# Flamingo-style two-layer block, one core: a new place in the step for the fourth gate product, half the context transform, the latents and the last transposes

### Which function is being tuned?

```python
def block(x, ctx, ...):                                   # x, ctx: (8, 128, 512) f32
    # 1: autocorrelation attention, 8 heads, over ctx
    corr = ifft(fft(q) * conj(fft(k))).real               # q = layernorm(x), k = v = ctx
    w, idx = top_k(corr, 9); w = softmax(w)
    x = x + tanh(g_xattn[0]) * sum_i(w_i * v[min(idx_i + pos, 127)])
    # 2: sparse ffn: one of 32 hidden units per block, 56 blocks
    xf = layernorm(x)
    inter = xf @ c1_w.T @ c2_w.T                          # gate, rank 16, 1792 wide
    idx = argmax over each block of 32 of inter
    x = x + tanh(g_ffn[0]) * (relu(w1[idx] . xf) @ w2t[idx])
    # 3: latent attention, 16 heads of 32
    C_q, C_kv = layernorm(x) @ Wq_d, ctx @ Wkv_d
    attn = softmax((C_q @ W_qk) . C_kv / sqrt(32))
    x = x + tanh(g_xattn[1]) * (attn @ (C_kv @ Wv_u))
    # 4: per-head ffn on permuted columns
    t = layernorm(x)[:, perm] -> 16 heads of 32 -> up (128) -> gelu -> down
    x = x + tanh(g_ffn[1]) * t[:, unperm]
```

### What does the change do?

On TensorE, result_T(1) of a sequence moves from the end of its step to the next step, behind ffn_T; the second product of the context transform moves behind the transposes of attention_T; the latents move behind the first hidden chunk; the fourth gate product moves behind the second ffn_out. ScalarE's result(1) moves along, behind its ffn_T, and VectorE's masked_hidden(0) goes ahead of keys_low.

```diff
@@ scalar, step
                 if b:
                     ffn_T(sb_)
+                if t >= 3:
+                    result(1, t - 3, False)
                 if b:
                     gate_high(sb_)
...
                     result(0, sc, not a)
                 if not a:
                     gelu(0, 0, 2)
-                if c:
-                    result(1, sc, not a)
                 if not a:
+                    result(1, sc, True)
                     gelu(0, 2, 4)
@@ tensor
-            def context_coefficients(s):
+            def context_coefficients(s, js=(0, 1)):
...
-                for j in range(2):
+                for j in js:
@@ tensor, step
                 if b:
                     ffn_T(sb_)
+                if t >= 3:
+                    result_T(1, t - 3)
                 if a and t != 1:
-                    context_coefficients(sa)
+                    context_coefficients(sa, (0,) if c else (0, 1))
                 if b:
                     gate_1(sb_)
                 if c:
                     attention_T(sc)
+                if a and c:
+                    context_coefficients(sa, (1,))
                 if b:
                     gate_2(0, sb_)
+                    hidden(0, sb_)
                 if c:
                     latents(sc)
                 if b:
-                    hidden(0, sb_)
                     gate_2(1, sb_)
...
                     hidden_T(1, sb_)
-                    gate_2(3, sb_)
                 if a:
                     weights_T(sa)
                 if b:
                     ffn_out(1, sb_)
+                    gate_2(3, sb_)
...
                     head_up(0)
-                if c:
                     result_T(1, sc)
@@ vector, step
                     mask(0, sb_)
+                if b:
+                    masked_hidden(0, sb_)
                 if c:
                     keys_low(sc)
-                if b:
-                    masked_hidden(0, sb_)
```

### What does the profiler show before the change?

How to read it: one execution, slowest core, us unless ns; L and a number is a source line. 1 busy time by engine, 2 the same in 40 slices (tenths; PEclk the granted TensorE clock), 3 DMA queues, 4 the chain that set the end, 5 groups by cost and what they waited for, 6 DMA issues and landing times.

```text
span 435.0 us, 7334 instructions
## 1 busy us (share of the span) xinstructions
PE 393.0 (90%) x2643; PEld 280.1 (64%) x2643; DVE 325.5 (75%) x728; ACT 212.6 (49%) x589; POOL 73.6 (17%) x99
## 2 busy tenths in 40 slices
PE   6987979999999899989998999899989898989872
PEld 3435756777678666866786768766876687655441
DVE  3857995998689868986898789978997694645511
ACT  5637331755274616561747163816471445486430
POOL 1276464000110011001100110011000410100333
PEclk9899999999999999999999999999999999999995
DMA  8865300020002000200120011001000580101341
GB/s 275 298 193 192 118 2 25 2 73 2 28 22 73 2 24 26 73 1 14 36 74 0 2 50 62 14 0 50 22 5 27 146 312 0 31 21 38 91 163 48
DMA packets 19107, 28.65 MB, mean 66 GB/s; under 512 B 1664, under 2 KB 10880, under 8 KB 19072
## 3 DMA queue, kind: packets, MB, share of 16 engines
q1 hardware_dynamic: 9552, 17.50, 12.3%
q0 software_dynamic: 1552, 6.42, 4.3%
q10 hardware_dynamic: 7968, 4.26, 3.4%
HBM read 22.02 MB, written 6.29 MB: 65 GB/s over the span
## 4 chain that ended last, share of the span: by engine, by line
PE 45%; DVE 34%; ACT 9%; issue 7%; POOL 3%; DMA 1%; ACTq 0%; DVEq 0%; SPq 0%; POOLq 0%
PE bank L829 9%; PE bank L713 7%; PE bank L776 6%; PE bank L809 6%; DVE nsmax L1227 4%; PE bank L771 3%; DVE eq L1191 2%; DVE work L1122 2%; PE bank L931 2%; PE bank L735 2%; DVE bmax L1189 2%; DVE work L1134 2%; POOL rstd L427 2%; DVE ffn L1206 2%; PE bank L901 2%
## 5 line engine op out<-in xcount | busy, mean ns | idle before, releaser
L587 ACT ACTIVATE probs_all<-bank,nsmax 128x128 f32<-128x128 f32 x128 | 45.1, 390 | 27.0 <-DVE nsmax L1227 27.0
L425 POOL TENSOR_TENSOR vare<-mv,eps 128x1 f32<-128x1 f32 x32 | 6.0, 189 | 297.9 <-DVE mv L1111 297.9
L550 ACT ACTIVATE hT_hi<-bank 128x512 fp32r<-128x512 f32 (+1 forms) x32 | 17.4, 544 | 76.6 <-PE bank L713 76.6
L829 PE MATMUL bank<-w_hi,hT_hi 128*128 128x512 f32 x112 | 35.7, 435 | 1.5 <-ACT hT_hi L550 1.2
L809 PE MATMUL bank<-w_hi,x1T_hi 128*128 128x512 f32 (+1 forms) x128 | 34.1, 388 | 0.8 <-issue 0.5
L829 PE MATMUL bank<-w_hi,hT_lo 128*128 128x512 f32 x112 | 32.1, 402 | 0.9 <-DVE hT_lo L1266 0.3
L809 PE MATMUL bank<-w_hi,x1T_lo 128*128 128x512 f32 (+1 forms) x128 | 31.3, 366 | 0.0
L829 PE MATMUL bank<-w_lo,hT_hi 128*128 128x512 f32 x112 | 31.3, 395 | 0.0
L809 PE MATMUL bank<-w_lo,x1T_hi 128*128 128x512 f32 (+1 forms) x128 | 31.3, 366 | 0.0
L776 PE MATMUL bank<-work,inv 128*128 128x512 f32 x64 | 29.0, 596 | 1.6 <-DVE work L1160 1.6
L713 PE MATMUL bank<-ident,probs_all 128*128 128x128 f32 x192 | 28.0, 274 | 1.7 <-ACT probs_all L587 0.9
(11 more groups left out here) (155 smaller groups left out, 880.3 us busy)
## 6 DMA issues: line engine op xcount, KB each, us to landing
probs_all<-in_w SPq DMA_DIRECT2D x8, 512.0 KB, 4.0
scratch<-probs_all ACTq DMA_DIRECT2D x14, 256.0 KB, 2.3
ctx_in<-in_ctx SPq DMA_DIRECT2D x8, 256.0 KB, 3.1
x_and_x<-in_x SPq DMA_DIRECT2D x8, 256.0 KB, 3.8
q_and_va<-in_ctx_t SPq DMA_DIRECT2D x8, 256.0 KB, 2.6
x_and_x2n<-in_w SPq DMA_DIRECT2D x3, 512.0 KB, 5.6
q_and_va<-in_w SPq DMA_DIRECT2D x3, 512.0 KB, 3.7
probs_all<-in_c2r SPq DMA_DIRECT2D x2, 448.0 KB, 7.9
```

The source lines that it names most:

```text
L550: act.activation(hT_hi[:, 0:n], bank[4][:, 0:n], ACT.Copy).then_inc(b_hT.sem, 1)
L587: e = act.activation(pr[:, k % 2, r, :], score_bank(k, s)[:, r * P:(r + 1) * P], ACT.Exp, bias=nsmax[:, r, k:k + 1], accum_out=sums[:, r, ...
L829: m = pe.matmul(bank[7][:], x[:, k * P:(k + 1) * P], w[:, k0 // P + k, :], start=q == 0 and j == 0, stop=q == nq - 1 and j == len(passes) - 1)
```

### How long did it take before?

| what | us |
|---|---|
| three runs | 434.91, 435.10, 435.49 |
| profiled execution, its own time | 436.85 |
| its span in the trace | 435.0 |
| TensorE busy | 393.0 (90%) |
| VectorE busy | 325.5 (75%) |
| ScalarE busy | 212.6 (49%) |
| chain that ended last, TensorE / VectorE / ScalarE | 45% / 34% / 9% |
| one steady step (result_T(1) to the next, 206.53 to 251.12) | 44.59 |
| in it, from start to start on TensorE: transposes of four blocks | 0.44 |
| both products of the context transform | 1.72 |
| first gate product | 0.43 |
| latents | 1.00 |
| first hidden chunk | 2.91 |

### Did it help?

New time over old: 1.0151, so slower.

The changed kernel took 442.7 us (median of four runs, 438.92 to 443.48) against 435.0 us; the ratio over all their runs, which is not the quotient of the two medians, is 1.0151 with a 95% interval of 1.0117 to 1.0184. The profiled execution took 443.48 us, with a span of 441.7 us. The forecast was 436.4 us.

A forecast was written before the change was run, and what follows sets the result against it. TensorE and VectorE were taken to hand the limit to each other, with the front of the step deciding. Six steps at about +0.25 us, less some 0.2 in the last: 435.1 + 1.3 = 436.4 us, range 433.2 to 437.9.

The forecast's parts named there:

- TensorE's wait of 1.11 us ahead of the fourth gate product: Steady step, TensorE waiting for VectorE's second mask: moving the product takes the wait from the queue, not from the step.
- 0.2 for the product: Second ffn_out of a full step: the moved fourth gate product, about 0.2 us, now follows in series.
- 0.14 of slack: Second ffn_out's last four products: hT_lo ends at 234.95, they began at 235.09, so at most 0.14 us is won.
- the chain behind them makes the correlation products 0.2 us late: Front of a full step: transposes through latents, copies and keys_low put correlation products at about 217.0, against 216.84.
- Plus 0.25 us in each of six full steps, 1.5 us: Per full step: 0.2 late, minus 0.14 slack, plus 0.2 gate product, about +0.25 us; times six 1.5 us.
- the last step returns 0.2 us: Step without a next batch: may return some 0.2 us, since its first hidden chunk starts earlier.
- The way to the other side, 433.0 us,: Full steps: first mask 0.35 us earlier and cheaper latents move the whole VectorE run up, six times 0.35, giving 433.0 us.

### Why was the prediction wrong?

The main cause of the measured 442.7 against 435.0 us is one step that the prediction didn't look at. In step t = 1, which has no sublayer 3 yet, the fourth gate product, behind the second ffn_out, starts VectorE's last mask 1.0 us later. Two of its operations are then held up behind GpSimd's weight splits, which write the low parts of weights (2.18 and 2.07 us, where one was, at 2.10 us). TensorE idles 3.38 instead of 1.09 us ahead of the mixing products, the last ones of sublayer 1, and in the profiled execution its clock falls to 1.2 GHz and these take 6.77 instead of 3.70 us. Two of the other three executions look the same by their time and mean clock; the third, 438.92 us at 0.994, looks as if its clock had held. In the profiled execution step 1 is 5.6 us of the 8.3 us that the steps lost; the six full steps are 1.4 and the last step 1.3, and the span's end came out 1.6 us shorter by the clock. With the gate product put back in that step alone the kernel took 437.59 us, and the step its length of before; with that move alone made in the kernel before, 440.29 us against 435.87. With GpSimd's splits held back until the mask was done, the two operations took 0.29 and 0.42 us and the step its length of before. With products whose results nobody reads put into TensorE's wait, the clock held and the mixing products took 3.70 us.

- *TensorE's wait of 1.11 us ahead of the fourth gate product is VectorE's lateness and would come back at the last products of the second ffn_out.* Right: they waited 0.59 us for hT_lo. With the gate product's move alone a full step was 0.08 us longer, where 0.2 for the product less 0.14 of slack, 0.06 us, was forecast.
- *The attention's transposes can't start before x2n, the input of sublayer 3, is normalised, and the chain behind them makes the correlation products 0.2 us late.* The mechanism was right: they came 0.15 us later after x2n (7.56 us against 7.41). With the latents ahead of the first hidden chunk again they came 0.06 us later (7.47), and a full step got 0.10 us shorter.
- *Plus 0.25 us in each of six full steps, 1.5 us.* Measured 0.24 us, 1.4 us: the 0.15 us above, and 0.1 us behind the correlation products.
- *The sum is six full steps, and the last step returns 0.2 us.* This is the step that failed. Step 1 has the moved gate product too and stood in the sum with nothing: it was 5.5 us longer, told from its third mask on, 2.4 us by the wait and 3.1 us by the clock. In it GpSimd splits weights, which it doesn't in the full steps, and TensorE has no attention work to fill a wait with. The last step had the wrong sign. Its first hidden chunk did start 1.0 us earlier, as forecast, but the step lost 1.3 us: in the kernel before, ScalarE was busy with context copies until it took the latents in a full step, but idle ahead of them in the last one, so there the latents' place behind the hidden chunk counted in full and made VectorE wait 1.01 us for the keys. With the latents ahead again it took 36.31 us, against 36.26 before and 37.53 after.
- *The way to the other side, 433.0 us,* rested on an earlier first mask; the mask did start earlier (2.39 us after x2n's normalisation began, against 2.78), but VectorE then waited 0.51 us for the keys.

That the operations with two SBUF inputs are the ones held up fits the Trainium skill, "SBUF — State Buffer", section "SBUF: two separate sides": VectorE and GpSimd share a port pair as an exclusive lock, and a VectorE operation with two SBUF inputs blocks until a GpSimd operation that reads SBUF and started first ends. The trace agrees: of the mask's operations the first with two SBUF inputs (key) took 2.18 us beside GpSimd and 0.29 us with the splits held back, while the comparison that reads PSUM and the reduction that reads one tensor of SBUF took 0.42 us each beside GpSimd.

What stays open: the 0.07 us a full step that is neither the gate product's (0.08) nor the latents' (0.10). It is left to the moved transposes and the split context transform, which weren't tried alone, and by the 0.06 us above most of it lies ahead of the correlation products. Open too is why the clock fell in some executions and not in others. The length of one wait doesn't settle it: with GpSimd's splits held back it fell in the last step behind waits of 0.25, 1.06 and 0.32 us, behind which the clock held in the changed kernel.

### What carries over to other kernels?

A pipeline's first and last steps run the same lists with other neighbours, so an order that is settled from a full step has to be followed through each step that isn't full; here the full steps cost 1.4 us as forecast and one filling step 5.5. Moving work out of an engine's wait wins little if the engine it waited for is needed again right behind: here the full steps got 0.08 us longer by it. The moved work's own consumer must be checked for what else runs at its new time. A longer wait on TensorE can have a second price, the lower clock behind it: here 3.1 us, against 2.4 us for the wait.

### What did the runs show of the hardware that was not expected?

- A 256-column VectorE operation on two bf16 tensors took 0.29 to 0.42 us alone and 2.07 to 2.18 us when it began 0.3 to 0.6 us behind the start of a 2.4 us GpSimd operation that reads SBUF. GpSimd's next operation began 0.07 to 0.08 us behind the end of the last, and VectorE's waiting one still ended within 0.3 us of that end, not behind the next one. A shift of 0.9 us against GpSimd's operations was enough to lose two operations instead of one.
- After 3.38 us in which TensorE waited, the granted clock was 0.50 from 66 to 72 us, although it was busy again from 66.44 us on; with 14 bf16 products of 512 columns in that wait, the clock was 0.994 or more over the whole span in all four runs. The same kernel without them once came out at 438.92 us with a clock of 0.994, so the fall is not certain in each execution. And it needs no wait as long as this one: with GpSimd's splits held back, the clock was 0.66 from 345 to 350 us, behind waits of 1.06 us and less.
